# Expert products of a mixture-of-experts block made of rounded high and low parts

### Which function is being tuned?

```python
xg = xpad[buf]                                        # (16, 256, 512)
gact = jax.nn.silu(jnp.einsum('ech,ehi->eci', xg, w_gate))
mid = gact * jnp.einsum('ech,ehi->eci', xg, w_up)
eout = jnp.einsum('eci,eih->ech', mid, w_down) * wbuf[..., None]
y = jnp.zeros((T + 1, h), x.dtype).at[buf.reshape(-1)].add(eout.reshape(-1, h))[:T]
```

### What does the change do?

The gathered columns, the hidden rows and all three weight matrices of an expert are each split into a rounded high part (ScalarE copies to float32r) and a rounded low part (the value minus its high part: VectorE for columns and hidden rows, GpSimd for weights). Each product is then three float32r products: high by high, high by low, low by high. The loads are three buffers deep instead of four; `slot_cols` and `emid` have one buffer, the high and low parts two.

```diff
@@ -1388,7 +1388,7 @@
 
     FT = ET
     FR = FI - (FT - 1) * P
-    DEEP = 4
+    DEEP = 3
     with ExitStack() as ctx:
         def sb(name, shape, dt=F32):
             return ctx.enter_context(nc.sbuf_tensor(name, shape, dt))
@@ -1397,9 +1397,14 @@
         wu = [first.wu] + [sb(f"wu{n}", [P, KC, FI]) for n in range(1, DEEP)]
         wd = [first.wd] + [sb(f"wd{n}", [P, FT, D]) for n in range(1, DEEP)]
         rows = [first.rows] + [sb(f"slot_rows{n}", [P, NSLOT, XW]) for n in range(1, DEEP)]
-        cols = [sb(f"slot_cols{n}", [P, KC, CAP]) for n in range(2)]
+        cols = sb("slot_cols", [P, KC, CAP])
+        cols_high, cols_low = ([sb(f"slot_cols_{w}{n}", [P, KC, CAP], F32R) for n in range(2)] for w in ("high", "low"))
+        in_high, in_low = ([[sb(f"{w}_{part}{n}", [P, KC, FI], F32R) for w in ("wg", "wu")] for n in range(2)] for part in ("high", "low"))
+        in_rounded, in_split, cols_rounded, cols_split = (sem(n) for n in ("in_rounded", "in_split", "cols_rounded", "cols_split"))
         sig = [sb(f"esig{n}", [P, CAP]) for n in range(2)]
-        mid = [sb(f"emid{n}", [P, FT, CAP]) for n in range(2)]
+        mid = sb("emid", [P, FT, CAP])
+        mid_high, mid_low = ([sb(f"emid_{w}{n}", [P, FT, CAP], F32R) for n in range(2)] for w in ("high", "low"))
+        wd_high, wd_low = ([sb(f"wd_{w}{n}", [P, FT, D], F32R) for n in range(2)] for w in ("high", "low"))
         e_out = [sb(f"e_out{n}", [P, NSLOT, D]) for n in range(2)]
         add_to = [sb(f"add_to{n}", [P, NSLOT], I32) for n in range(2)]
         nothing = sb("nothing", [P, NSLOT], I32)
@@ -1418,6 +1423,7 @@
         turned, cols_ready, gu_done, sig_ready, act_ready, mid_ready = (sem(n) for n in ("eturned", "ecols_ready", "egu_done", "esig_ready", "eact_ready", "emid_ready"))
         d_done, e_ready, to_ready = sem("ed_done"), sem("e_ready"), sem("eto_ready")
         nothing_ready = sem("nothing_ready")
+        wd_rounded, wd_split, mid_rounded, mid_split = (sem(n) for n in ("wd_rounded", "wd_split", "emid_rounded", "emid_split"))
 
         rows_of = xg.rearrange("(e s p) d -> e p s d", e=NE, p=P)
         block = ctx.enter_context(nc.Block())
@@ -1441,10 +1447,32 @@
                 number = rows[e % DEEP][:, :, D].bitcast(I32)
                 pool.tensor_tensor(add_to[e % 2][:, :], number, nothing[:, :], ALU.add).then_inc(to_ready, 1)
 
+            def split_in(e):
+                if e >= 2:
+                    pool.wait_ge(gu_done, (e - 1) * FT)
+                for m, w in enumerate((wg[e % DEEP], wu[e % DEEP])):
+                    pool.wait_ge(in_rounded, 2 * e + m + 1)
+                    pool.tensor_tensor(in_low[e % 2][m][:, :, :], w[:, :, :], in_high[e % 2][m][:, :, :].bitcast(F32), ALU.subtract).then_inc(in_split, 1)
+
+            def split_down(e):
+                pool.wait_ge(wd_rounded, e + 1)
+                if e >= 2:
+                    pool.wait_ge(d_done, NSLOT * (e - 1))
+                for f in range(FT):
+                    M = P if f < FT - 1 else FR
+                    last = pool.tensor_tensor(wd_low[e % 2][0:M, f, :], wd[e % DEEP][0:M, f, :],
+                                              wd_high[e % 2][0:M, f, :].bitcast(F32), ALU.subtract)
+                last.then_inc(wd_split, 1)
+
             pool.memset(nothing[:, :], 0).then_inc(nothing_ready, 1)
             pool.wait_ge(nothing_ready, 1)
             stage(0)
+            split_in(0)
+            split_down(0)
             for e in range(NE):
+                if e + 1 < NE:
+                    split_in(e + 1)
+                    split_down(e + 1)
                 pool.wait_ge(to_ready, e + 1)
                 pool.wait_ge(e_ready, NSLOT * (e + 1) + 1)
                 if e:
@@ -1461,10 +1489,14 @@
             def modulate(e):
 
                 act.wait_ge(turned, e + 1)
+                if e:
+                    act.wait_ge(cols_split, e)
                 for k in range(KC):
-                    last = act.activation(cols[e % 2][:, k, :], ps_x[:, k, :], ACT.Identity,
+                    last = act.activation(cols[:, k, :], ps_x[:, k, :], ACT.Identity,
                                           bias=kept.mod_cols[:, 2, k:k + 1], scale=kept.mod_cols[:, 3, k:k + 1])
                 last.then_inc(cols_ready, 1)
+                act.wait_ge(cols_ready, e + 1)
+                act.activation(cols_high[e % 2][:, :, :], cols[:, :, :], ACT.Copy).then_inc(cols_rounded, 1)
 
             def hidden(e):
                 for f in range(FT):
@@ -1473,10 +1505,42 @@
 
                     act.wait_ge(mid_ready, e * FT + (f if f >= 2 else 1))
                     act.activation(sig[f % 2][0:M, :], ps_gu[f % 2][0:M, 0, :], ACT.Sigmoid).then_inc(sig_ready, 1)
-
+                    if f:
+                        round_hidden(e, f - 1)
+                round_hidden(e, FT - 1)
+
+            def round_hidden(e, f):
+                M = P if f < FT - 1 else FR
+                act.wait_ge(mid_ready, e * FT + f + 2)
+
+                if e >= 2:
+                    act.wait_ge(d_done, NSLOT * (e - 1))
+                act.activation(mid_high[e % 2][0:M, f, :], mid[0:M, f, :], ACT.Copy).then_inc(mid_rounded, 1)
+
+            def round_in(e):
+                act.wait_ge(in_loaded[e % DEEP], 32 * (e // DEEP + 1))
+                if e >= 2:
+                    act.wait_ge(gu_done, (e - 1) * FT)
+                for m, w in enumerate((wg[e % DEEP], wu[e % DEEP])):
+                    act.activation(in_high[e % 2][m][:, :, :], w[:, :, :], ACT.Copy).then_inc(in_rounded, 1)
+
+            def round_down(e):
+                act.wait_ge(down_loaded[e % DEEP], 32 * (e // DEEP + 1))
+                if e >= 2:
+                    act.wait_ge(d_done, NSLOT * (e - 1))
+                for f in range(FT):
+                    M = P if f < FT - 1 else FR
+                    last = act.activation(wd_high[e % 2][0:M, f, :], wd[e % DEEP][0:M, f, :], ACT.Copy)
+                last.then_inc(wd_rounded, 1)
+
+            round_in(0)
             modulate(0)
+            round_down(0)
             for e in range(NE):
                 hidden(e)
+                if e + 1 < NE:
+                    round_in(e + 1)
+                    round_down(e + 1)
                 if e + 1 < NE:
                     modulate(e + 1)
 
@@ -1490,28 +1554,33 @@
                 last.then_inc(turned, 1)
 
             def hidden(e):
-                pe.wait_ge(cols_ready, e + 1)
-                pe.wait_ge(in_loaded[e % DEEP], 32 * (e // DEEP + 1))
+                pe.wait_ge(cols_split, e + 1)
+                pe.wait_ge(in_split, 2 * e + 2)
                 for f in range(FT):
                     M = P if f < FT - 1 else FR
 
                     pe.wait_ge(mid_ready, e * FT + (f if f >= 2 else 1))
-                    for half, w in enumerate((wg[e % DEEP], wu[e % DEEP])):
+                    for half in range(2):
                         for k in range(KC):
-                            last = pe.matmul(ps_gu[f % 2][0:M, half, :], w[:, k, f * P:f * P + M], cols[e % 2][:, k, :],
-                                             start=(k == 0), stop=(k == KC - 1))
+                            at = slice(f * P, f * P + M)
+                            pe.matmul(ps_gu[f % 2][0:M, half, :], in_high[e % 2][half][:, k, at], cols_high[e % 2][:, k, :], start=(k == 0), stop=False)
+                            pe.matmul(ps_gu[f % 2][0:M, half, :], in_high[e % 2][half][:, k, at], cols_low[e % 2][:, k, :], start=False, stop=False)
+                            last = pe.matmul(ps_gu[f % 2][0:M, half, :], in_low[e % 2][half][:, k, at], cols_high[e % 2][:, k, :],
+                                             start=False, stop=(k == KC - 1))
                     last.then_inc(gu_done, 1)
 
             def down(e):
-                pe.wait_ge(down_loaded[e % DEEP], 32 * (e // DEEP + 1))
-                pe.wait_ge(mid_ready, (e + 1) * FT + 1)
+                pe.wait_ge(wd_split, e + 1)
+                pe.wait_ge(mid_split, (e + 1) * FT)
 
                 pe.wait_ge(e_ready, NSLOT * e + 1)
                 for s in range(NSLOT):
                     for f in range(FT):
-                        M = P if f < FT - 1 else FR
-                        last = pe.matmul(ps_d[s][:, :], mid[e % 2][0:M, f, s * P:(s + 1) * P], wd[e % DEEP][0:M, f, :],
-                                         start=(f == 0), stop=(f == FT - 1))
+                        M, at = P if f < FT - 1 else FR, slice(s * P, (s + 1) * P)
+                        pe.matmul(ps_d[s][:, :], mid_high[e % 2][0:M, f, at], wd_high[e % 2][0:M, f, :], start=(f == 0), stop=False)
+                        pe.matmul(ps_d[s][:, :], mid_high[e % 2][0:M, f, at], wd_low[e % 2][0:M, f, :], start=False, stop=False)
+                        last = pe.matmul(ps_d[s][:, :], mid_low[e % 2][0:M, f, at], wd_high[e % 2][0:M, f, :],
+                                         start=False, stop=(f == FT - 1))
                     last.then_inc(d_done, 1)
 
 
```

(19 more changed lines are left out.)

### What did one profiled run look like?

One profiled execution on the slowest core, in us unless ns is written; L12 is line 12 of the kernel. 1 busy time (PEld: TensorE's weight loads), 2 busy tenths in 40 slices (PEclk: granted clock), 3 DMA queues, 4 the chain that ended last, 5 costly groups with the idle time before them and its releaser, 6 DMA issues. The chain is left out here.

```text
span 4499.3 us, 76142 instructions
## 1 busy us (share of the span) xinstructions
PE 4330.7 (96%) x21176; PEld 2639.1 (59%) x21176; DVE 3104.3 (69%) x5374; ACT 3097.3 (69%) x6476; POOL 3432.4 (76%) x1797
## 2 busy tenths in 40 slices
PE   6869999999999999999999999999999969999998
PEld 4546666666566666666666665666666535444566
DVE  4558888888788888887887888888888622522222
ACT  1339988899889888988998898889889823100111
POOL 1329999999899989998999999899989920287011
PEclk9979999999999999999999999999999979999999
DMA  4221111011011001100110110011111022232464
GB/s 148 91 87 42 46 45 34 21 39 25 22 39 25 22 21 44 23 23 21 42 25 22 39 24 22 21 42 25 36 34 39 19 70 68 79 116 83 165 181 105
DMA packets 235837, 233.33 MB, mean 52 GB/s; under 512 B 138045, under 2 KB 138045, under 8 KB 234880
## 3 DMA queue, kind: packets, MB, share of 16 engines
q1 hardware_dynamic: 209744, 186.73, 14.5%
q0 software_dynamic: 14848, 17.12, 1.7%
q10 hardware_dynamic: 10800, 24.25, 1.5%
HBM read 132.17 MB, written 86.07 MB: 49 GB/s over the span
## 5 line engine op out<-in xcount | busy, mean ns | idle before, releaser
L654 POOL TENSOR_TENSOR pool_sum<-pool_sum,probs 128x1024 f32<-128x1024 f32 x1152 | 2747.7, 2385 | 107.4 <-POOL pool_sum L654 1.3
L726 ACT ACTIVATE probs<-ps_s 128x512 f32<-128x512 f32 x4096 | 2127.5, 608 | 301.0 <-PE ps_s L767 277.0
L853 DVE TENSOR_REDUCE chunk_max<-ps_max 128x1 f32<-128x512 f32 x3072 | 1924.8, 681 | 461.4 <-PE ps_max L752 453.0
L752 PE MATMUL ps_max<-k_ext,q_ext 96*128 96x512 f32 x4096 | 1762.3, 432 | 42.3 <-issue 16.2
L752 PEld LDWEIGHTS ps_max<-k_ext,q_ext 96*128 96x128 f32 x4096 | 1265.4, 309 | 644.0 <-ACT unused L701 431.5
L767 PE MATMUL ps_s<-q_ext,k_ext 98*128 98x512 f32 x4096 | 1640.8, 401 | 1.2 <-ACT probs L726 1.0
L775 PE MATMUL ps_acc<-probs,v_ext 128*32 128x512 f32 x8192 | 991.7, 602 | 1.0 <-ACT probs L726 1.0
L767 PEld LDWEIGHTS ps_s<-q_ext,k_ext 98*128 98x128 f32 x4096 | 793.3, 194 | 22.1 <-ACT probs L726 12.2
L851 DVE TENSOR_REDUCE chunk_max<-ps_max 128x1 f32<-128x1024 f32 x512 | 621.4, 1214 | 32.2 <-PE ps_max L752 31.6
L701 ACT ACTIVATE unused<-ps_max,first_bias 128x1024 f32<-128x1024 f32 x512 | 570.9, 1115 | 20.0 <-ACT first_bias L697 2.0
L775 PEld LDWEIGHTS ps_acc<-probs,v_ext 128*32 128x32 f32 x8192 | 214.6, 109 | 498.3 <-issue 497.1
(11 more groups left out here) (180 smaller groups left out, 2951.3 us busy)
## 6 DMA issues: line engine op xcount, KB each, us to landing
acc_parts<-acc_copy SPq DMA_DIRECT2D x512, 64.0 KB, 2.0
q_ext<-q_part SPq DMA_DIRECT2D x384, 64.0 KB, 1.9
q_part<-early SPq DMA_DIRECT2D x16, 1024.0 KB, 5.6
x_ring<-x SPq DMA_DIRECT2D x64, 256.0 KB, 2.7
wg<-in_L_ffn_w_gate_dram SPq DMA_DIRECT2D x16, 704.0 KB, 5.2
wu<-in_L_ffn_w_up_dram SPq DMA_DIRECT2D x16, 704.0 KB, 7.4
xg<-blank SPq DMA_DIRECT2D x16, 529.0 KB, 3.2
slot_rows<-xg SPq DMA_DIRECT2D x16, 529.0 KB, 3.9
```

What stands on the lines that cost most here:

```text
L654: pool.tensor_tensor(pool_sum[n][:, :], before[:, :], probs[POOL_FIRST + i][:, :], ALU.add).then_inc(pool_step, 1)
L726: act.activation(probs[j][:, m * BLK:(m + 1) * BLK], ps_s[:, place_of(kt, first), :], ACT.Exp, scale=SCALE).then_inc(exp_done, 1)
L752: pe.matmul(ps_max[:, i % 4, :], q_ext[n][0:QROWS, :].rearrange("r (p j) -> r p j", j=TPB)[:, :, j], k_ext[0:QROWS, part * BLK:(part + 1) ...
L853: ve.tensor_reduce(chunk_max[n][:, t, part - 1:part], ps_max[:, i % 4, :], AX.X, ALU.max).then_inc(max_done, 1)
```

### What were the times without the change?

| what | value |
|---|---|
| time, median of 3 | 4500.63 us (4497.01 to 4501.44) |
| the profiled execution, its time / span | 4501.28 us / 4499.3 us |
| busy over the span: PE, DVE, ACT, POOL | 96%, 69%, 69%, 76% |
| last stretch of the dense part on PE ends | 4203.1 us |
| granted clock of TensorE 4203 to 4206, 4206 to 4214, 4216 on | 0.76, 0.50, 1.00 |
| first transposes of the expert phase; first and last hidden product begin or end | 4207.2 us; 4211.1 and 4481.3 us |
| end of the last down product | 4488.15 us |
| one 128x256 pass: modulation and sigmoid (ScalarE), product (VectorE) | 0.49, 0.38, 0.42 us |
| busy, 4225 to 4242 us: PE, DVE, ACT, POOL | 16.7, 4.0, 2.9, 3.4 us |

### Faster or slower?

Change in run time: +1.4%.

| kernel | median, us | ratio to before (95% interval) |
|---|---|---|
| before | 4499.93 | |
| changed | 4562.45 | 1.0140 (1.0127 to 1.0153) |

The change costs 62.5 us. The profiled execution took 4559.51 us, its span is 4557.8 us. The expert phase, from GpSimd's first instruction in it to the end of the last indirect DMA instruction, went from 285.9 us (4207.14 to 4493.07) to 350.1 us (4200.98 to 4551.06): the whole loss lies there. It began 6.2 us sooner in this execution than in the one of before, though the code ahead of it is the same; over all profiled executions of this study that start lies between 4200.98 and 4207.14 us.

What follows compares the result with a forecast made beforehand. After the change, hidden products, clock loss and the serial chain bound each period: 9.2 + 2 + 10.7 = 21.9 us. Fifteen periods add 71 us, the start 4, the end gives back 1: 4500 + 73, about 4573; predicted 4572 us (4540 to 4612).

Steps and rivals of the forecast that it cites:

- What costs: Expert phase: TensorE alone saves about 2.3 us per expert, but making the next expert's parts opens a larger gap; slower, 0.94.
- a new gap: From one expert's last hidden product to the next expert's first: a chain of 10.7 us, with TensorE standing over 4 us.
- The forecast period: One expert's period: 9.2 us hidden products, 2 us clock loss and 10.7 us chain, 21.9 us.
- The products: Hidden stage on TensorE: 72 rounded products of 256 columns at 0.125 to 0.13 us each, 9.2 us.
- The two ends: Expert phase: the start adds 4 us for rounding and subtracting the first weights; the last down products give back 1 us.
- The clock: Hidden stage after the gap: TensorE standing over 4 us costs it the clock, 2 us again each time.
- ScalarE's chain: Between hidden stages: last hidden rows, weight roundings, modulation, columns' rounding and VectorE's subtraction end last, 10.7 us.
- GpSimd's two subtractions of weights: Between hidden stages: they end slightly sooner than the 10.7 us chain, at 3.2 + 6.5 us.
- VectorE's subtraction of the columns: End of the chain between hidden stages: rounding the columns and this subtraction of 1024 take 2.4 us together.
- The weights' rounding: ScalarE between hidden stages: two weight roundings of 1408 columns, at 0.84 ns a column, take 2.7 us.
- The strongest rival: Rounding runs ahead of the hidden stage; period becomes TensorE's 15 us, ending near 4465 us; chance of faster 0.04.

### Why was the prediction right, and which steps of it were off?

The prediction was 4572 us (4540 to 4612), slower with 0.94; the kernel took 4562.45 us, 62.5 us more than before, where 72 were forecast. Point by point:

**What costs.** The prediction said that TensorE gains about 2.3 us per expert from the rounded products and loses more in a new gap between one expert's hidden products and the next one's, as the next weights' and columns' parts are made one after the other there. That was right in kind. The forecast period was 21.9 us; the trace shows hidden products of 8.4 us at full clock, about 1.9 us for the low clock, and a gap of 10.8 us from hidden products to hidden products: 21.1 us by this sum and 21.17 us measured, where it was 17.18. With the weights of two experts alone rounded and their parts used again for the other 14 (which leaves out part of the computation), and the rest kept, the kernel took 4479.55 us, faster than before: the gain of TensorE is real, 1.9 us per expert (17.18 to 15.25 us), and the loss is all in the making of the weights' parts.

**The products.** 0.125 to 0.13 us for a product of 256 columns was 0.01 too much: they start 0.117 us apart at full clock. A hidden stage is 8.4 us at full clock and not 9.2; over 16 experts that is about 13 us. That the forecast was only 10 us high is in part luck, since the two ends of the phase went the other way.

**The two ends.** The prediction added 4 us at the start and took 1 us off at the end for shorter last down products. The first hidden product came 4.9 us later after the phase's start than before. From there to the last expert's first hidden product the time grew by 58.0 us. The end took 1.3 us more, not 1 us less: the last down products started 2.3 us after the hidden ones instead of 1.4, behind the split of the last hidden rows, and took 5.98 us instead of 5.39, at a granted clock of 0.72 from 4540 to 4546 where it was 1.00 before. Together that is the 64 us by which the expert phase grew.

**The clock.** Two microseconds per expert were taken from a first stage of 12.43 us instead of 10.36. With four filling products in the gap the granted clock stayed at 1.00 and the kernel took 4535.34 us: 27 us in all, 1.7 per expert. Right in kind and nearly in size. The Trainium skill, in "TensorE: Matmul & The Clock Gate", under "What's actually happening", has the two levels: 1.2 GHz for an idle array, 2.4 GHz for a busy one. The trace agrees: behind a gap of 4 us the granted clock was 0.50 from 4317 to 4319, and 1.00 from 4321 on.

**Which wait ends last: the step that missed.** The prediction let ScalarE's chain end last and GpSimd's two subtractions of weights "slightly sooner", and let VectorE's subtraction of the columns run with nothing in its way, at 2.4 us together with their rounding; the two took 2.9. In the trace that subtraction ended 1.1 us after GpSimd's subtraction of the up weights, whenever it was issued: with ScalarE's rounding of the down weights taken from ahead of the columns it was issued 1.56 us sooner, took 3.39 instead of 1.83 us, and the time did not move (4563.83 us). That the sum of the wrong chain was close (10.7 against 10.8 us) is luck. GpSimd's subtractions ended where the prediction had them, 9.6 us behind the last hidden product (9.7 forecast), but VectorE's 1.1 us came on top. ScalarE's chain with a subtraction of 1.23 us, the time it takes where GpSimd is idle, would have been over after about 10.1 us, an estimate from the 4313.97 us at which it was issued: its rounding of the down weights took 1.56 us and not 1.8, its modulation 1.82 and not 1.95. The weights' rounding was right at 1.36 us a matrix, though the stated working, 0.84 ns a column from 598 ns for 512 columns, does not give it without a fixed part of about 0.17 us that the prediction leaves unsaid.

**The strongest rival was priced by the order alone.** The prediction's way to a kernel that is not slower was that ScalarE rounds ahead of the hidden stage; the period would then be 15 us and the time about 4465 us. With that order and nothing else the kernel took 4599.32 us, 37 us slower than the changed one. There GpSimd's subtractions fall into the stretch in which VectorE makes the hidden rows, and one VectorE subtraction of 256 columns stood for 8.34 us instead of 0.41, in 14 of 16 experts. Once the weights' subtractions were made on VectorE as well, the same order gave 4471.37 us, 0.9939 of before (0.9923 to 0.9956).

**The main cause**, then: the parts of the next expert's weights are made in a serial stretch between two hidden stages, which made each period 21.17 us instead of 17.18. TensorE stands 3.9 us at the end of that stretch and loses its clock too: of the 62.5 us, about 27 are the low clock. Putting ScalarE's rounding ahead, with GpSimd still subtracting the weights, did not hide the stretch, since one of VectorE's subtractions stood behind GpSimd's. The runs show the pair of moves that undoes it (4562 to 4471 us) and that the one alone, the order, makes it worse (4599 us). How much the other alone would give is open, and so is what another order of GpSimd's own program would: in the kernel with the rounding ahead GpSimd stood idle for 9.8 us just before its subtractions ran into VectorE's.

The Trainium skill names the wait of VectorE behind GpSimd in "SBUF — State Buffer", under "Who interferes with whom": a VectorE instruction with two SBUF inputs contends with a GpSimd instruction that reads SBUF, and one with at most one SBUF input, outside certain modes, does not. The trace agrees on both: the subtraction with two inputs in SBUF stood for 8.34 us, the product with one input in PSUM took 0.42 us right beside the same GpSimd work.

### What carries over to other kernels?

In this kernel, subtractions given to an otherwise idle GpSimd were not free, because VectorE had operations with both inputs in SBUF in the same stretch; count such pairs before pricing either engine, and look for a VectorE operation that is long for its shape and ends at a fixed distance behind a GpSimd one. When a gap opens before a TensorE stage, add the clock to it: here a gap of 4 us cost 1.7 us more. And where two chains meet in one wait, shorten the one that the profile names: if nothing moves, as here with 1.56 us taken out of ScalarE's chain, the other was last.

### What did the runs show of the hardware that was not expected?

- A VectorE subtraction with both inputs in SBUF stood not for one GpSimd instruction but for five in a row, 8.34 us, although GpSimd passes from one to the next in between. In the changed kernel VectorE did get in: the subtraction of the columns ended 1.1 us after `wu_low`, while `wd_low` was still to be done. What decides between the two stays open.
- It goes the other way as well: with the weights' subtractions on VectorE, GpSimd's `add_to` of 2 columns, 187 ns before, took 1283 ns on average, and an indirect DMA instruction 2138 ns instead of 1557. Neither was on the path there.
- The low clock did not last equally long behind equal gaps. Behind gaps of 3.9 to 4.0 us, 12 of the changed kernel's hidden stages took 10.1 to 10.3 us and three took 11.4 us.
- VectorE subtracts 1408 columns of float32 in about 1.6 us where GpSimd takes 3.2 us.
- float32r products of 256 columns start 0.117 us apart and those of 512 columns 0.23 us apart at full clock; a float32 product of 512 columns takes two passes of 0.43 us. Three rounded products of 512 columns thus take 0.70 us where one float32 product takes 0.86.
